# Routed experts over rows gathered by expert through DRAM, in place of dense passes over all rows

**Profiler page.** The page is one execution under the profiler, slowest core; times in us unless marked ns, Lnnn a source line. Parts: engine busy times, 40 slices in busy tenths (PEclk is TensorE's granted clock), DMA queues, the critical chain, the costliest instruction groups (busy, mean ns, idle before and its releaser), DMA issues.

```text
span 355.8 us, 7220 instructions
## 1 busy us (share of the span) xinstructions
PE 308.8 (87%) x2379; PEld 231.5 (65%) x2414; DVE 274.0 (77%) x563; ACT 158.5 (45%) x284; POOL 93.6 (26%) x121
## 2 busy tenths in 40 slices
PE   0572299999979969879999999999999999999994
PEld 0440189888868869468756676667667666766763
DVE  6977846696973974998679988787888888788884
ACT  3773323346354355584354345344434534443440
POOL 4891401229298187554500000000000000000000
PEclk9998579999996995898699999999999999999998
DMA  6999101123241100000000000000000000000033
GB/s 200 326 150 267 24 2 31 32 52 121 74 132 42 55 0 0 2 0 2 1 3 0 0 0 1 0 0 0 0 0 0 0 0 0 0 0 0 0 111 125
DMA packets 26304, 15.58 MB, mean 44 GB/s; under 512 B 17841, under 2 KB 24113, under 8 KB 26289
## 3 DMA queue, kind: packets, MB, share of 16 engines
q1 hardware_dynamic: 26288, 15.40, 16.9%
HBM read 11.20 MB, written 2.10 MB: 37 GB/s over the span
## 4 chain that ended last, share of the span: by engine, by line
PE 69%; DVE 13%; POOL 7%; issue 4%; ACT 4%; DMA 2%; DVEq 1%; SPq 0%; ACTq 0%; POOLq 0%
PE bank L613 26%; PE bank L599 24%; PE bank L510 5%; PE bank L499 4%; POOL rs L271 3%; DMA w_hi<-ctxT 2%; PE bank L578 2%; ACT xn L670 2%; DVE state L934 1%; PE bank L524 1%; PE bank L487 1%; PE bank L485 1%; PE bank L534 1%; POOL nb L273 1%; POOL mv L268 1%
## 5 line engine op out<-in xcount | busy, mean ns | idle before, releaser
L613 PE MATMUL bank<-w_hi,vaug 128*128 (+1 forms) x576 | 102.0, 276 | 0.4 <-DVE vaug L1071 0.3
L782 ACT ACTIVATE q_tok<-bank 128x512 f32<-128x512 f32 x72 | 42.9, 597 | 98.7 <-PE bank L599 98.7
L599 PE MATMUL bank<-kT,w_hi 128*128 128x512 bf16 x277 | 83.4, 379 | 2.2 <-POOL kT L408 0.8
L613 PE MATMUL bank<-w_lo,vaug 128*128 (+1 forms) x288 | 79.4, 276 | 0.0
L1066 DVE TENSOR_TENSOR vaug<-q_tok 128x512 f32<-128x512 f32 x72 | 49.3, 691 | 23.8 <-ACT q_tok L782 22.7
L1081 DVE SCALAR_TENSOR_TENSOR x_all<-bank,weight,x_all 128x256 f32<-128x256 f32 x144 | 59.7, 478 | 6.6 <-PE bank L613 6.2
L613 PEld LDWEIGHTS bank<-w_hi,vaug 128*128 128x128 bf16 x576 | 57.0, 99 | 11.7 <-issue 1.3
L599 PE MATMUL bank<-kT,w_lo 128*128 128x512 bf16 x136 | 51.5, 379 | 0.0
L1071 DVE TENSOR_TENSOR vaug<-vaug 128x512 bf16<-128x512 f32 x72 | 46.5, 686 | 0.2 <-issue 0.2
L599 PEld LDWEIGHTS bank<-kT,w_hi 128*128 (+1 forms) x288 | 28.2, 98 | 28.1 <-issue 1.7
L922 DVE SCALAR_TENSOR_TENSOR p_sb<-bank,d_sb 128x512 f32<-128x512 f32 x32 | 22.1, 689 | 25.6 <-PE bank L499 14.3
(11 more groups left out here) (145 smaller groups left out, 362.2 us busy)
## 6 DMA issues: line engine op xcount, KB each, us to landing
w_stage<-experts SPq DMA_DIRECT2D x9, 512.0 KB, 4.3
x_all<-x SPq DMA_DIRECT2D x4, 512.0 KB, 7.4
w_hi<-ctxT SPq DMA_DIRECT2D x4, 512.0 KB, 8.0
vaug<-ctx SPq DMA_DIRECT2D x16, 128.0 KB, 4.0
q_pad<-qT SPq DMA_DIRECT2D x32, 64.0 KB, 2.1
out<-x_all SPq DMA_DIRECT2D x4, 512.0 KB, 2.9
consts<-row SPq DMA_DIRECT2D x1, 133.0 KB, 5.1
gate_raw<-gate_w SPq DMA_DIRECT2D x1, 48.0 KB, 3.3
```

What stands on the lines that cost most here:

```text
L599: last = mm(bank[2 * (b % 2) + h][:], w[:, e, 0, k, h * P:(h + 1) * P], xx[:, b, k, :], start=(k == 0 and m == 0), stop=(k == KC - 1 and m ...
L613: last = mm(bank[4 + 2 * (b % 2) + c // 2][:, at:at + D], s[:, b % 2, h, c * P:(c + 1) * P], w[:, e, 1, h, :], start=(h == 0 and m == 0), ...
L782: s.activation(relu_z[:, b % 2, h, :], bank[2 * (b % 2) + h][:], ACT.Relu).then_inc(relu_ok, 1)
```

**Starting point.**

| | us |
|---|---|
| median of 3 runs (lowest, highest) | 357.15 (354.72, 359.09) |
| the profiled execution, its own time | 358.94 |
| the profiled execution, its span | 355.8 |
| busy: TensorE / VectorE / ScalarE / GpSimd | 308.8 / 274.0 / 158.5 / 93.6 |
| mean granted TensorE clock, share of full | 0.934 |

**Computes.**

```python
def ffn(x, gate_w, lb_bias, w1, w2, cfc, cproj):      # E = 8 experts, K = 2, D = H = 256
    logits = einsum('btd,ed->bte', x, gate_w)
    _, idx = top_k(logits + lb_bias, 2)
    w = sigmoid(take_along_axis(logits, idx)); w = w / (sum(w) + 1e-6)
    we = einsum('nke,nk->ne', one_hot(idx, 8), w)      # zero but for the two chosen
    hidden = square(relu(einsum('nd,ehd->neh', x, w1)))
    expert_out = einsum('neh,edh->ned', hidden, w2)
    moe_out = einsum('ned,ne->nd', expert_out, we)
    return moe_out + square(relu(x @ cfc.T)) @ cproj.T # shared expert

x = x + tanh(g_xattn) * attention(layernorm(x), ctx)
x = x + tanh(g_ffn) * ffn(layernorm(x))
```

**Modification.** Only the shared expert still passes over all rows. For the eight routed experts each row is written twice, once for each expert chosen, into a DRAM buffer `xs`, at a position counted with matmuls against a triangular matrix; beside its 256 columns go the number of the row's place in the result and its weight. Each expert has a region of 9 blocks of 256 rows in `xs`, filled up behind its last row with rows that name no place. Then 23 units of 256 rows are loaded, transposed, passed through the expert that a table in SBUF names for the unit (the weights are addressed by a register), scaled by the rows' weights, and written row by row into a DRAM buffer `ys`. At the end `ys` is loaded and both results of each row are added. There are 4 input buffers (`XB`) and 3 output buffers (`YB`).

```diff
+UNIT = 256; HALF = UNIT // P; BLOCKS = T // UNIT + 1; REGION = BLOCKS * UNIT
+NU = (2 * T + E * (UNIT - 1)) // UNIT            # 23
+ROW = D + 2; XB, YB = 4, 3; NOWHERE = 1 << 20
 # SyncE
+            sp.wait_ge(table_ok, 1)
+            tails = [sp.value_load(tail_tab[0:1, e:e + 1], ...) for e in range(E)]
+            for e in range(E):
+                sp.dma_start(xs[bass.ds(tails[e], UNIT)]..., fill...).then_inc(filled, 16)
+            sp.wait_ge(table_ok, 2)
+            sp.wait_ge(filled, 16 * (E + 1))
+            sp.wait_ge(sent, 16 * 2 * C * B)
+            for u in range(NU):
+                at = sp.value_load(block_tab[0:1, u:u + 1], min_val=0, max_val=E * BLOCKS)
+                if u >= XB:
+                    sp.wait_ge(returned[(u - XB) % YB], 16 * HALF * ((u - XB) // YB + 1))
+                sp.dma_start(x_in[:, u % XB], xs[bass.ds(at * UNIT, UNIT)]...).then_inc(l_unit[u % XB], 16)
+            sp.wait_ge(acc_ok, B)
+            for i in range(YB):
+                sp.wait_ge(returned[i], 16 * HALF * len(range(i, NU, YB)))
             for b in range(B):
-                sp.wait_ge(acc_ok, (NE - 1) * B + b + 1)
+                sp.dma_start(y_tok[b // 2][:, b % 2], ys[b * S * 2:(b + 1) * S * 2]...).then_inc(l_y[b], 16)
+            for b in range(B):
+                sp.wait_ge(y_ok, b + 1)
                 sp.dma_start(out[b]..., x_all[:, b]).then_inc(stored, 16)
 # GpSimd
+            def send(b, k, c):
+                g.indirect_dma_start(
+                    out=xs, out_offset=bass.IndirectOffsetOnAxis(ap=slot[:, b, k, c:c + 1].bitcast(U32), axis=0),
+                    in_=img(b)[:, c, k, :], in_offset=None, ...).then_inc(sent, 16)
+            for b in range(B):
+                gp.wait_ge(slot_ok, b + 1)
+                gp.wait_ge(row_ok, b + 1)
+                for k in range(2):
+                    for c in range(C):
+                        send(b, k, c)
+                    if b == 0 and k == 0:
+                        expert_norm(B - 1)
+            for u in range(NU):
+                gp.wait_ge(l_unit[u % XB], 16 * (u // XB + 1))
+                gp.wait_ge(u_ya, u + 1)
+                gp.wait_ge(u_yb, u + 1)
+                for j in range(HALF):
+                    g.indirect_dma_start(
+                        out=ys, out_offset=bass.IndirectOffsetOnAxis(ap=x_in[:, u % XB, j, D:D + 1].bitcast(U32), axis=0),
+                        in_=y_sb[:, u % YB, j, :], in_offset=None, ...).then_inc(returned[u % YB], 16)
 # TensorE
-            with pe.Fori(1, NE) as e:
-                up(e, 0)
-                down(e - 1, B - 1)
-                for b in range(1, B):
-                    up(e, b)
-                    down(e, b - 1)
-            down(NE - 1, B - 1)
+            of = [pe.value_load(expert_tab[0:1, u:u + 1], min_val=1, max_val=E) for u in range(2)]
+            unit_transpose(0)         # each: 4 transposes, after l_unit
+            unit_transpose(1)
+            unit_up(0, of[0])         # each: 12 matmuls of 256 columns
+            for u in range(NU):
+                if u + 2 < NU:
+                    of.append(pe.value_load(expert_tab[0:1, u + 2:u + 3], min_val=1, max_val=E))
+                    unit_transpose(u + 2)
+                if u + 1 < NU:
+                    unit_up(u + 1, of[u + 1])
+                unit_down(u, of[u])   # each: 12 matmuls of 256 columns
 # ScalarE: high part of a unit's rows, relu, square, half of the scaled result;
 # the normalised rows are written a second time
+            for u in range(NU):
+                unit_relu(u)
+                if u + 2 < NU:
+                    unit_high(u + 2)
+                unit_y(u)
 # VectorE
+            choose(3)                 # rank of the experts; likewise for batches 0 to 2
+            weigh(3)                  # weights of the two chosen
+            place(3)                  # positions in xs
+            tables()                  # tails, block and expert of each unit
+            square(3)
+            accumulate(2)
+            accumulate(3)
+            for u in range(NU):
+                unit_square(u)
+                if u + 2 < NU:
+                    unit_low(u + 2)
+                unit_y(u)
+            for b in range(B):
+                combine(b)            # two additions of 128x1024
```

More of the change, by code:

```diff
@@ L26 @@
 MIXED = 3
+T = B * S
+UNIT = 256
+HALF = UNIT // P
+BLOCKS = T // UNIT + 1
+REGION = BLOCKS * UNIT
+NU = (2 * T + E * (UNIT - 1)) // UNIT
+ROW = D + 2
+XB, YB = 4, 3
+NOWHERE = 1 << 20
 LN_EPS, EPS, W_EPS = 1e-5, 1e-6, 1e-6
@@ L30, with gated_block @@
 LOWEST = -3.0e38
-def gated_block(nc, x, ctx, ctxT, experts, gate_w, gate_b, row, route_w, out):
+def gated_block(nc, x, ctx, ctxT, experts, gate_w, gate_b, row, route_w, xs, ys, out):
     es = ExitStack()
@@ L63, in gated_block, with img @@
             .rearrange("p (b k s) -> p b k s", b=B, k=KC)
+        img2 = q_pad[:].rearrange("p t h s -> p (t h s)").bitcast(F32)[:, 0:C * 2 * ROW]\
+            .rearrange("p (c k d) -> p c k d", c=C, k=2)
+        img3 = w_stage[:].rearrange("p i a k d -> p (i a k d)")[:, 0:C * 2 * ROW]\
+            .rearrange("p (c k d) -> p c k d", c=C, k=2)
+        def img(b):
+            return img01[:, b] if not isinstance(b, int) or b < 2 else (img2, img3)[b - 2]
         ident = sb("ident", [P, P])
@@ L130, in gated_block @@
                         .rearrange("p (t h s) -> p t h s", t=2, h=KC) for i in (1, 2))
[L131 to L138, removed]
+        unit_z, unit_sq = relu_z[:, :, 0], sq
@@ new lines, in gated_block @@
+        unit_hi, unit_lo = (t[:, :, 0].rearrange("p u (h s) -> p u h s", h=KC) for t in (sq_hi, sq_lo))
+        y_sb = p_sb[:].rearrange("p a s -> p (a s)")[:, 0:YB * HALF * D].rearrange("p (u j d) -> p u j d", u=YB, j=HALF)
+        x_in = img01[:].rearrange("p b c k d -> p (b c k d)")[:, 0:XB * HALF * ROW].rearrange("p (u j d) -> p u j d", u=XB, j=HALF)
+        xu = q_pad[:].rearrange("p t h s -> p (t h s)")[:, 2 * C * 2 * ROW:][:, 0:4 * KC * UNIT]\
+            .rearrange("p (u t k s) -> p u t k s", u=2, t=2, k=KC)
@@ new lines, in gated_block @@
+        y_tok = [t[:].rearrange("p t b k s -> p (t b k s)").bitcast(F32)
+                 .rearrange("p (b c k d) -> p b c k d", b=2, c=C, k=2) for t in (qT2, kT2)]
+        ltri = sb("ltri", [P, P], BF16)
+        ones_b = sb("ones_b", [P, P], BF16)
+        fill = sb("fill", [P, ROW])
+        logits = sb("logits", [P, B, C, E])
+        probs = sb("probs", [P, B, C, E])
+        biased = sb("biased", [P, C, E])
+        lead, tied = (t[:, 0:1].rearrange("p a s -> p (a s)")[:, at:at + C * E * E].rearrange("p (t n) -> p t n", t=C)
+                      for t, at in ((d_sb, 0), (d_sb, C * E * E)))
@@ new lines, in gated_block @@
+        rank = sb("rank", [P, C, E])
+        chosen = sb("chosen", [P, C, E], BF16)
+        onehot = sb("onehot", [P, 2, C, E])
+        picked = sb("picked", [P, 2, C, E])
+        prob_k = sb("prob_k", [P, 2, C])
+        total = sb("total", [P, C])
+        pos = sb("pos", [P, C, E])
+        slot = sb("slot", [P, B, 2, C], I32)
+        base = sb("base", [P, E])
+        first_row = sb("first_row", [P, E])
+        first_row_i = sb("first_row_i", [P, E], I32)
+        multiples = sb("multiples", [P, E])
@@ new lines, in gated_block @@
+        multiples_i = sb("multiples_i", [P, E], I32)
+        unit_no = sb("unit_no", [P, NU])
+        unit_no_i = sb("unit_no_i", [P, NU], I32)
+        count = sb("count", [1, E])
+        over = sb("over", [1, E, E])
+        n_units = sb("n_units", [1, E])
+        zeros8 = sb("zeros8", [1, E])
+        unit_end = sb("unit_end", [1, E])
+        jump = sb("jump", [1, E])
+        passed = d_sb[0:1, 1, 0:NU * E].rearrange("p (u e) -> p u e", u=NU)
+        n_passed = sb("n_passed", [1, NU])
@@ L181, in gated_block @@
         xT_psum, xT_hi_ok, xT_f_ok, xT_lo_ok = sem("xT_psum"), sem("xT_hi_ok"), sem("xT_f_ok"), sem("xT_lo_ok")
-        biased_ok, lead_ok = sem("biased_ok"), sem("lead_ok")
-        logit_psum, logit_ok, sel_exp_ok = (
-            sem(n) for n in ("logit_psum", "logit_ok", "sel_exp_ok"))
+        logit_psum, logit_ok, sel_exp_ok = (sem(n) for n in ("logit_psum", "logit_ok", "sel_exp_ok"))
+        chosen_ok, pos_psum, pos_free, slot_ok = (sem(n) for n in ("chosen_ok", "pos_psum", "pos_free", "slot_ok"))
+        route_const, fill_ok, row_ok, table_ok = (sem(n) for n in ("route_const", "fill_ok", "row_ok", "table_ok"))
         up_ok, relu_ok, hi_ok, sq_ok, lo_ok, down_ok, acc_ok = (
             sem(n) for n in ("up_ok", "relu_ok", "hi_ok", "sq_ok", "lo_ok", "down_ok", "acc_ok"))
+        sent, filled = sem("sent"), sem("filled")
+        l_unit = [sem(f"l_unit{i}") for i in range(XB)]
+        u_x, u_hi, u_lo, u_up, u_relu, u_sq_hi, u_sq, u_sq_lo, u_down = (
+            sem(n) for n in ("u_x", "u_hi", "u_lo", "u_up", "u_relu", "u_sq_hi", "u_sq", "u_sq_lo", "u_down"))
+        u_ya, u_yb = sem("u_ya"), sem("u_yb")
```

(284 more changed lines are left out.)

170 lines of the change are left out of this document (105 added, 65 removed).

**Estimate beforehand.** The prediction took the units to be bound by the loop of store, landing, load and TensorE work: first unit's end 219 us, 22 units at 5.8 us (128), end 20, together 367 us, range 335 to 400.

**Outcome.** Slower: a run takes 13.8% more time than it did.

| | before | after |
|---|---|---|
| median, 10 runs each, us (lowest, highest) | 358.14 (354.72, 360.56) | 407.92 (403.18, 409.45) |
| ratio, 95% interval | | 1.1379 (1.1323 to 1.1435) |
| span of the profiled execution, us | 355.8 | 401.6 |
| busy, us: TensorE / VectorE / ScalarE / GpSimd | 308.8 / 274.0 / 158.5 / 93.6 | 250.8 / 220.1 / 145.0 / 165.6 |
| mean granted TensorE clock | 0.934 | 0.796 |

The kernel is 13.8% slower. The profiled execution took 403.35 us by its own time and was among the fastest. The page's 40 slices (10 us each here) show three new stretches: TensorE nearly empty in slices 21 and 22, half busy behind that, and empty in the last two slices, where the DMA engines are busy to 8 and 9 tenths.

The account below looks back on a forecast made before the run.

Parts of the forecast that it names:

- the loop through DRAM: In the routed units: a load waits for the return four units before; two units take 11.7 us, 5.8 each.
- the loop outside TensorE: In each two-unit round: scaling 0.5 us, two indirect stores at 1.3, landing 2.1, load about 2.5, handing over some 0.4.
- The price of an indirect store: On GpSimd, for sends and returned results: taken as 1.3 us, from small operations that span 0.21 to 2.36 us.
- TensorE's 3.6 us in the round: In the loop's round: 24 matmuls at 2.62 us and four transposes at 1.0 us.
- the start: Ahead of the units: 32 indirect stores, 42 us from about 165 us, then landing, load, first passes; first unit ends near 219.
- The prediction's case for the faster side: Whole kernel: stores cost GpSimd 0.2 to 0.5 us, start near 205, unit 4.6, end about 328; faster by over 2%: 0.31.
- the end: Behind the units: last return 5 us, loads 3, 16 additions of 0.70, store 2.9; 22 us, less overlap, counted as 20.
- The prediction's 5.2 us for each of the 32 dense steps: Kernel before, experts 1 to 8: TensorE-bound stretch of 177.7 us, each of its 32 steps about 5.2 us.

**Why the prediction was right in direction and too small.**

**The main cause of the slowdown is the loop through DRAM.** With four input buffers, the load of a unit waits until the result of the unit four before it has been stored; TensorE, in order, meets that load two units later. So two units share one round trip of store, load and compute, 13.79 us on average in the trace, or 6.9 us a unit; with the loop out of the way a unit takes 4.13 us. With six input buffers and nothing else changed the kernel took 353.9 us in place of 407.9, a ratio to the kernel before of 0.984 (0.978 to 0.989) in place of 1.138 (1.132 to 1.144). The prediction named this loop as what binds the units, and that was right. The direction was right by little: 367 us lies 2.5% above the 358.1 us before.

**Right in sum, in part by luck: the loop outside TensorE.** The forecast gave 0.5 us for scaling, 2.6 for two indirect stores, 2.1 for landing, 2.5 for the load and 0.4 for handing over, 8.1 us in all. From the start of a scaling at 244.68 us to the transposes at 252.87 us it was 8.19 us, and 8.4 on average over nine rounds. The parts differ: stores and landing took 3.91 us together and not 4.7, because the data landed 2.42 us after the start of the second store's row; handing over, whose 0.4 us were the author's estimate, took 1.1 us, the load 2.7 and scaling 0.49. The price of an indirect store, which no row gave and which was taken as 1.3 us, held: of the 32 stores that distribute the rows, most of those back to back start 1.28 us apart.

**The step that failed: TensorE's 3.6 us in the round.** 2.62 of them were the price of 24 matmuls in the dense passes, where TensorE hardly stops (39.79 of 40 us busy from 190 to 230 us) and the granted clock is 1.00. In the loop it idles some 4 us in each round, and the granted clock over the units was 0.77 to 0.82 (240 to 360 us). In the round shown TensorE starts again at 252.87 us with the clock at 0.50; 12 matmuls take 2.56 us, as in six of the nine rounds, instead of 1.31, and its part of the round is 5.4 us on average. With 8.4 us outside TensorE that makes 13.8 us where 11.7 was forecast, and 146.6 us from the first to the last scaled unit where 128 was. This mis-sized stretch is the largest error, 18.6 us, some 16 of them TensorE's part (nine rounds, 1.8 us each). Filling the idle time with matmuls whose result is unused raised the clock to 1.00, shortened the round to 11.48 us, the stretch to 124.7 us and the kernel to 388.2 us. From 240 to 280 us the clock is 0.77 where TensorE waits and 1.00 where the wait is filled.

**Too early: the start.** The first unit was to end near 219 us and was scaled at 230.45. The forecast let the 32 indirect stores set it, issued without a pause from 165 to about 207 us. They ran from 156.3 to 211.8 us, with pauses (for the positions of a batch's rows, among others), so that the near agreement is in part luck. What the first load waited for was another path, which wasn't in the sum: the tables that say where each expert's rows end were ready only when the last batch was routed, at 200.6 us, and filling the ends of the regions behind them (register loads, eight issues, 6.42 us to landing) lasted until 217.4 us. The prediction's case for the faster side let routing set the start, near 205 us, which is nearer to the trace, but left out the fills too. The first unit, with no unit ahead of it and the clock at 0.76 (220 to 240 us), took 9.5 us from transposes to scaling. Together 11.5 us.

**Too short: the end.** 20 us were forecast, 24.5 measured. The loads of `ys` were put at 3 us; but 4 MB are loaded in four transfers of 1 MB, and the last landed 12.23 us after its issue, 13.9 us after the last result was returned. Against that, the forecast counted 16 additions of 0.70 us, 11.2 us, behind the loads; there are eight of 1.23 us, six of them start before the last load has landed, and 2.5 us are left. What remains of these two errors is 4.5 us.

The three terms account for the span of the profiled execution: 367 + 18.6 + 11.5 + 4.5 = 401.6 us. The median of the runs, 407.9 us, is 6.3 us more: 1.75 us because an execution's time is longer than its span, the rest because the profiled one was faster than most; where the others lost it no trace shows. The prediction's 5.2 us for each of the 32 dense steps was a little low, since 172.6 us make 5.4 each; nothing in its sum rests on that.

**Why less matmul work gains so little even without the loop.** With six buffers the routed stretch, from the first transposes to the last scaling, was 100.1 us (228.99 to 329.06) against 172.6 us of dense passes, 72.5 us less. Of that the start gives back 50.9 us (the first transposes at 228.99 against the first expert's matmul at 178.13 us: routing, sends, fills), and the end 19.2 us (24.3 against 5.1). What is left is 2.4 us of span. A unit there took 4.13 us, of which TensorE's matmuls and transposes fill 3.2; in the other 0.9 us TensorE waits for nothing that the profile shows, and its cause is open.

**What to carry to other kernels.**

When a buffer's reload waits for the store of its result, draw the loop, count the units that fit into one round trip, and compare that with what the engines need per unit: here five buffers were enough and four cost 54 us. Price the work inside such a loop at the clock that TensorE gets after its wait (here 12 matmuls in 2.56 us), not at the one of an unbroken stretch (1.31 us). Work that waits for the routing of all rows, and results that return through DRAM, add a start and an end: here 50.9 and 19.2 us against 72.5 us saved in the middle.

**What the runs showed of the hardware that was not expected.**

TensorE does the same useful work faster when it is given useless work: 320 extra matmuls in the waits made the kernel about 20 us shorter (388.2 against 407.9 us, a ratio to the kernel before of 1.080 against 1.138), with the granted clock at 1.00 in place of 0.77 in the same stretch.

The same eight register loads on SyncE took 4.8 us in the changed kernel's trace and about 10 us in those with five buffers, with six, and with the waits filled. The cause is open.
